# A two-step graph kernel with top-p attention on one core: a shorter threshold search, maxima inside the fallback look, and other places for the adjacency units

## What was changed

The second step's search begins at exp(-0.8) of the mean probability instead of 0.1 of it, has six coarse trials instead of seven, and the first three of them instead of two use only the five leading candidates of each run. In the second step the maxima of the next pair are no longer all taken ahead of the branch: without the look they are taken before the settling, with it one follows each operation of the look, up to 38 per tile, two follow each operation of the flag reduction, and the rest come after. The first pair's exponentials move ahead of the first body and those of the second pair into it. The first body has two R units instead of three, and the second step's bodies have six times three and six times four.

```diff
--- before.py
+++ after.py
@@ -29,15 +29,18 @@
     assert STEPS == 2 and NT % 2 == 0
 
 
-    LOG_RANGE = float(np.log(NP / DROP) + 0.1)
+
+
+    LEAST_SHARE = [DROP, float(np.exp(-0.8))]
+    LOG_RANGE = [float(np.log(NP / f) + 0.1) for f in LEAST_SHARE]
     RUN = [13 * P // 8, P // 4]
     NRUN = [NP // r for r in RUN]
     NC = [8 * n for n in NRUN]
-    COARSE = [6, 7]
+    COARSE = [6, 6]
     FINE = [0, 3]
 
-    FIRST, RANKS = 2, 5
-    FACT = [float(np.exp(LOG_RANGE / 2 ** (k + 1))) for k in range(max(c + f for c, f in zip(COARSE, FINE)))]
+    FIRST, RANKS = 3, 5
+    FACT = [[float(np.exp(g / 2 ** (k + 1))) for k in range(c + f)] for g, c, f in zip(LOG_RANGE, COARSE, FINE)]
     SLACK = 2e-6
     BIG = 1e30
     PARTS = 8
@@ -50,14 +53,15 @@
     K_FULL = 42
     QUARTERS = 4
     READ_BEHIND = 8
+    HELD, LAST_HELD = 38, 2
     QW = NP // QUARTERS
     HALF = [NP // 2, N - NP // 2]
 
 
 
 
-    START_R, TURN_R = 3, 8
-    STEP_R = [4, 3] * 5 + [3, 3, 0]
+    START_R, TURN_R = 2, 8
+    STEP_R = [3] * 6 + [4] * 6 + [0]
 
     EARLY = (NT - 4) // CH, (NT - 2) // CH
     assert START_R + TURN_R + sum(STEP_R) == 2 * NT
@@ -117,7 +121,9 @@
         add_unit(b, "R", 0, n)
     for c in range(NCH):
         b.emit[c] = (0, 1, c)
-    b.exps[1] = [(0, 0, k) for k in range(5)]
+    b.first_exps = [(0, 0, k) for k in range(5)]
+    for k in range(5):
+        b.exps[NCH + 2 + k] = [(0, 1, k)]
     for p in range(NPAIR):
         more = p + 2 < NPAIR
         b = new_body(True, 0, p, 0)
@@ -134,9 +140,7 @@
         else:
             for c in range(EARLY[0], EARLY[1]):
                 b.emit[NCH + c - EARLY[0]] = (1, 0, c)
-        if p == 0:
-            b.first_exps = [(0, 1, k) for k in range(5)]
-        elif p + 1 < NPAIR:
+        if 0 < p < NPAIR - 1:
             b.first_exps = [(0, p + 1, 4)]
     b = new_body(False, 1, -1, 0)
     for n in range(TURN_R):
@@ -800,13 +804,14 @@
                 def __init__(self, s, p):
                     self.s, self.p, self.n = s, p, 0
                     self.total = 2 * NRUN[s]
+                    self.limit = self.total
 
                     self.order = [((min((r + 1) * RUN[s], N) - 1) // BANK, xx, r) for r in range(NRUN[s]) for xx in range(2)]
                     self.order.sort()
 
                 def step(self, count=1):
                     for _ in range(count):
-                        if self.n == self.total:
+                        if self.n == self.limit:
                             return
                         c, xx, r = self.order[self.n]
                         if self.n == 0 or self.order[self.n - 1][0:2] != (c, xx):
@@ -822,6 +827,12 @@
                 def finish(self):
                     self.step(self.total - self.n)
 
+                def again(self):
+
+                    other = Runs(self.s, self.p)
+                    other.n = self.n
+                    return other
+
                 def chunk(self, c):
 
                     self.step(sum(1 for o in self.order if o[0] <= c) - self.n)
@@ -889,7 +900,7 @@
 
             def search(link, s, par):
                 n = NC[s]
-                C, F = COARSE[s], FINE[s]
+                C, F, fact = COARSE[s], FINE[s], FACT[s]
 
                 def c(xx):
                     return cand[:, par, xx, 0:n]
@@ -908,15 +919,15 @@
                 link.post(v.tensor_scalar(two(DROPZ), z, DROP, None, ALU.mult))
                 link.post(v.tensor_scalar(two(LEAST), z, 1e-12, None, ALU.mult))
                 link.post(v.tensor_tensor(two(BUDGET), csum[:, par, :], z, ALU.subtract))
-                link(v.tensor_scalar(two(THR), z, DROP * FACT[0] / NP, None, ALU.mult))
+                link(v.tensor_scalar(two(THR), z, LEAST_SHARE[s] * fact[0] / NP, None, ALU.mult))
                 link.post(v.tensor_tensor(two(BUDGET), two(BUDGET), two(DROPZ), ALU.add))
                 if s:
-                    trials(link, leading, leading_scratch, FACT[0:FIRST], FACT[FIRST])
+                    trials(link, leading, leading_scratch, fact[0:FIRST], fact[FIRST])
                     link.post(v.tensor_tensor(two(BUDGET), two(BUDGET), csum_low[:, par, :], ALU.add))
-                trials(link, c, scratch, FACT[FIRST if s else 0:C], FACT[C] if F else 1.0)
-                up = FACT[C - 1] / (FACT[C] if F else 1.0)
+                trials(link, c, scratch, fact[FIRST if s else 0:C], fact[C] if F else 1.0)
+                up = fact[C - 1] / (fact[C] if F else 1.0)
                 if F:
-                    link.post(v.tensor_scalar(two(COARSE_LO), two(THR), (1.0 - SLACK) / FACT[C], None, ALU.mult))
+                    link.post(v.tensor_scalar(two(COARSE_LO), two(THR), (1.0 - SLACK) / fact[C], None, ALU.mult))
                 link(v.tensor_scalar(two(S2), two(THR), up * (1.0 + SLACK), None, ALU.mult))
                 for xx in range(2):
                     link.post(below(scratch(xx), c(xx), one(S2, xx), one(LOWW, xx)))
@@ -946,8 +957,8 @@
                     def scratch(xx):
                         return junkS[:, xx, :]
 
-                    trials(link, c, scratch, FACT[C:C + F], 1.0)
-                    link(v.tensor_scalar(two(S2), two(THR), FACT[C + F - 1] * (1.0 + SLACK), None, ALU.mult))
+                    trials(link, c, scratch, fact[C:C + F], 1.0)
+                    link(v.tensor_scalar(two(S2), two(THR), fact[C + F - 1] * (1.0 + SLACK), None, ALU.mult))
                     link.post(below(scratch(0), c(0), one(S2, 0), one(LOWW, 0)))
                     link(below(scratch(1), c(1), one(S2, 1), one(LOWW, 1)))
 
@@ -1010,9 +1021,9 @@
             def load_flag(n):
                 return dve.value_load(flag_i[n:n + 1, 0:1], min_val=0, max_val=3)
 
-            def level(e, xx):
-
-                link = Chain(s_slow)
+            def level(e, xx, runs):
+
+                link = Chain(s_slow, runs, 1)
                 w, half = NP // SUB, NP // 2
                 line = junkC[:, :, :].rearrange("p x n -> p (x n)")
                 same = junkS[:, :, :].rearrange("p x n -> p (x n)")
@@ -1021,7 +1032,7 @@
                 link(v.tensor_reduce(one(COUNT, xx), junkS[:, xx, :], AX.X, ALU.add))
                 link(v.tensor_scalar(one(COUNT, xx), one(COUNT, xx), 1.0, None, ALU.max))
                 link(v.reciprocal(one(COUNT, xx), one(COUNT, xx)))
-                link(v.tensor_scalar(one(COUNT, xx), one(COUNT, xx), AIM * LOG_RANGE / 2 ** COARSE[1], 1.0, ALU.mult, ALU.add))
+                link(v.tensor_scalar(one(COUNT, xx), one(COUNT, xx), AIM * LOG_RANGE[1] / 2 ** COARSE[1], 1.0, ALU.mult, ALU.add))
                 link(v.scalar_tensor_tensor(out=one(HI, xx), in0=one(THR, xx), scalar=1.0 - SLACK, in1=one(COUNT, xx),
                                             op0=ALU.mult, op1=ALU.mult))
                 for h in range(2):
@@ -1174,7 +1185,7 @@
                     if p + 1 < NPAIR:
                         runs.step(READ_BEHIND)
                     code = load_flag(0)
-                    if p + 1 < NPAIR:
+                    if p + 1 < NPAIR and s == 0:
                         runs.finish()
 
                     def by_tile():
@@ -1205,16 +1216,36 @@
 
 
                     with dve.If(code < 1):
+                        if s and p + 1 < NPAIR:
+                            runs.again().finish()
                         settle()
                     with dve.If(code > 0):
                         if s:
+
+                            slow = [load_flag(1 + xx) for xx in range(2)]
                             for xx in range(2):
-                                with dve.If(load_flag(1 + xx) > 1):
-                                    level(e, xx)
-                            link = Chain(s_slow)
+                                share = min(HELD, runs.total - runs.n) if p + 1 < NPAIR else 0
+                                with dve.If(slow[xx] > 1):
+                                    held = runs.again() if share else None
+                                    if share:
+                                        held.limit = held.n + share
+                                    level(e, xx, held)
+                                    if share:
+                                        held.step(runs.n + share - held.n)
+                                if share:
+                                    with dve.If(slow[xx] < 2):
+                                        runs.again().step(share)
+                                    runs.n += share
+                            link = Chain(s_slow, runs if p + 1 < NPAIR else None, LAST_HELD)
                             reduce_flags(link)
+                            if p + 1 < NPAIR:
+                                runs.step(READ_BEHIND)
                             dve.wait_ge(s_slow, link.n)
+                            if p + 1 < NPAIR:
+                                runs.step(READ_BEHIND)
                             left = load_flag(0)
+                            if p + 1 < NPAIR:
+                                runs.finish()
```

## The computation

```python
def top_p_attention(X, W1, W2, W3):
    q, k = X @ W1.T @ W2.T, X @ W3.T
    probs = softmax(q @ k.T)
    idx = argsort(-probs); sp = take_along_axis(probs, idx); cs = cumsum(sp)
    mask = zeros(bool).at[rows, idx].set(cs - sp < 0.9)
    A = probs * mask
    return A / maximum(A.sum(-1), 1e-12)

R = adj + eye(N); R = R / R.sum(-1)
for n in range(2):
    A = top_p_attention(Xa, W1, W2, W3)
    Xf = R @ Xf
    Xa = A @ Xa
    Z = Z + Xf @ U1[n].T + Xa @ U2[n].T
h = layernorm(X + Z) * ln_g + ln_b
out = layernorm(x + h)
```

## Baseline

| what | value |
| --- | --- |
| time, median of 3 runs | 1511.83 us (1508.19 to 1513.77) |
| profiled execution | 1509.09 us, span 1507.3 us |
| VectorE (DVE) busy | 1345.2 us, 89% |
| TensorE (PE) matmuls busy | 1233.6 us, 82%, mean granted clock 0.916 |
| ScalarE (ACT) busy | 923.7 us, 61% |
| VectorE's share of the chain of waits | 64%, TensorE 20% |
| VectorE idle before the first and the second search | 9.72 and 9.46 us |
| first row scale of an attention pair written | 72.7 us |
| tiles that took `level`, that took `full` | 6 of 26, 0 |

### One profiled run, no edit

The page is one execution under the profiler, slowest core; times in us unless marked ns, Lnnn a source line. Parts: engine busy times, 40 slices in busy tenths (PEclk is TensorE's granted clock), DMA queues, the critical chain, the costliest instruction groups (busy, mean ns, idle before and its releaser), DMA issues.

```text
span 1507.3 us, 29809 instructions
## 1 busy us (share of the span) xinstructions
PE 1233.6 (82%) x9162; PEld 1040.8 (69%) x9162; DVE 1345.2 (89%) x7093; ACT 923.7 (61%) x1974; POOL 351.2 (23%) x584
## 2 busy tenths in 40 slices
PE   8889999999997979998996958639891966729685
PEld 4767777777795978877886857538781856628685
DVE  5779998988967989899999989999998999989994
ACT  4688788788756565656665544626763654536653
POOL 0322132122112331321223102103330223203131
PEclk9999999999998989998998988869995987959897
DMA  5100000000022522230323130302221130301230
GB/s 194 47 2 2 2 2 2 2 2 2 2 92 85 179 103 92 93 136 3 137 91 93 47 137 2 137 1 92 92 96 42 47 137 1 138 1 51 88 85 8
DMA packets 16592, 96.44 MB, mean 64 GB/s; under 512 B 1251, under 2 KB 8930, under 8 KB 9730
## 3 DMA queue, kind: packets, MB, share of 16 engines
q1 hardware_dynamic: 16384, 94.14, 17.8%
HBM read 92.43 MB, written 1.70 MB: 62 GB/s over the span
## 4 chain that ended last, share of the span: by engine, by line
DVE 64%; PE 20%; ACT 7%; issue 7%; POOL 1%; DVEq 1%; DMA 0%; SPq 0%; ACTq 0%; POOLq 0%
DVE cand L816 20%; DVE junkC L867 15%; PE bank L602 11%; DVE E L1201 6%; PE bank L581 5%; DVE E L1203 3%; ACT E L679 2%; PE bank L542 2%; DVE slots L930 2%; DVE sub L1031 2%; DVE st L877 2%; DVE junkS L867 1%; ACT blkT L704 1%; DVE st L878 1%; DVE st L875 1%
## 5 line engine op out<-in xcount | busy, mean ns | idle before, releaser
L704 ACT ACTIVATE blkT<-bank 128x512 f32<-128x512 f32 (+1 forms) x728 | 407.4, 565 | 397.2 <-PE bank L581 393.2
L602 PEld LDWEIGHTS bank<-X,blkT 128*128 128x128 f32 x2704 | 332.0, 193 | 109.6 <-ACT blkT L704 71.2
L816 DVE MAX8 cand<-E 128x8 f32<-128x32 f32 (+1 forms) x2992 | 388.6, 189 | 18.2 <-ACT E L653 17.6
L602 PE MATMUL bank<-X,blkT 128*128 128x128 f32 (+1 forms) x2704 | 378.6, 283 | 16.4 <-ACT blkT L704 15.2
L581 PE MATMUL bank<-ident,E 128*128 128x128 f32 x1144 | 187.9, 290 | 187.3 <-DVE E L1203 187.3
L867 DVE SCALAR_TENSOR_TENSOR junkC<-cand,st 128x128 f32<-128x128 f32 (+2 forms) x416 | 279.1, 679 | 2.8
L581 PEld LDWEIGHTS bank<-ident,E 128*128 128x128 f32 x1144 | 147.7, 152 | 190.4 <-DVE E L1203 189.1
L581 PE MATMUL bank<-ident,S 128*128 128x128 f32 x1560 | 240.9, 274 | 12.2 <-POOL S L439 12.2
L542 PE MATMUL bank<-kT,Q 64*128 64x512 f32 (+1 forms) x728 | 198.5, 614 | 8.2 <-ACT E L653 7.6
L602 PE MATMUL bank<-YF,blkT 128*128 128x128 f32 x1352 | 187.5, 282 | 14.8 <-ACT blkT L704 14.8
L602 PEld LDWEIGHTS bank<-YF,blkT 128*128 128x128 f32 x1352 | 166.7, 194 | 47.3 <-ACT blkT L704 34.6
(11 more groups left out here) (220 smaller groups left out, 1349.7 us busy)
## 6 DMA issues: line engine op xcount, KB each, us to landing
S<-in_adj_dram SPq DMA_DIRECT2D x50, 1663.5 KB, 7.0
S<-in_adj_dram SPq DMA_DIRECT2D x2, 1455.6 KB, 8.4
X<-in_x_dram SPq DMA_DIRECT2D x6, 256.0 KB, 4.9
out_dram<-H SPq DMA_DIRECT2D x1, 1408.0 KB
S<-in_adj_dram SPq DMA_DIRECT2D x2, 194.9 KB, 9.5
u_in<-in_L_gnn_U_dram SPq DMA_DIRECT2D x4, 64.0 KB, 9.6
out_dram<-H SPq DMA_DIRECT2D x1, 128.0 KB
w_in<-in_L_gnn_W_dram SPq DMA_DIRECT2D x2, 32.0 KB, 2.1
```

The lines of the kernel that those rows point to most:

```text
L602: m = pe.matmul(bank[int(u.acc)][:, 0:width], blkT[:, slot, b * P:(b + 1) * P], rhs[:, j, 0:width], start=(j == 0), stop=(j == NT - 1))
L704: act.activation(blkT[:, slot, 0:w], BLK[early][slot][:, 0:w], ACT.Copy).then_inc(blk_done, 1)
L816: v.max(cand[:, par, xx, 8 * r:8 * r + 8], E[where_e[self.s, self.p]][:, xx, r * w:min((r + 1) * w, N)]).then_inc(s_max, 1)
```

## Measured

Run time went down by 3.2%.

The kernel after takes 1462.13 us (median of four runs, 1459.34 to 1465.32) against 1510.01 us: a ratio of 0.9681, 95% interval 0.9651 to 0.9711, or 48 us less. The profiled execution took 1459.34 us, its span is 1457.6 us.

What follows compares the result with a forecast made beforehand. The prediction took VectorE to bound the second step. Search -38, maxima hidden in the look -27, lost branch cover +5, start -8 and further looks +9 summed to -59 us: 1453 us, range 1427 to 1490.

Steps and rivals of the forecast that it cites:

- a cut in its search reaches the end: Second step: VectorE bounds it, so fewer search sums give -44 us over 13 pairs, counted as -38 for TensorE's little room.
- the wider window sends half a tile more into the look: Second step's search: a coarse window 1.7 times as wide may overflow its slots, half a look at 18 us, +9 us.
- The way to the other side: Second step: wider windows send six further tiles into the look, +108 us instead of +9, ending near 1552 us; slower 0.09.
- some 50 of the 91 remaining maxima hide in the look: Pairs with a look: maxima lie in the shadow of small operations and flag load, about 4.5 us for six pairs, -27 us.
- pairs without the look lose 5 us of cover for their branch: Second step, pairs without a look: the branch loses its cover, +5 us.
- the front gains 8 us: Start: one adjacency unit leaves and VectorE's 9.46 us wait before the second search mostly goes, -8 us.
- the unit taken from the front comes back in the second step beside VectorE's work: Second step: the adjacency unit removed from the start returns beside VectorE's work; no separate cost was given.
- TensorE leaves little room in pairs with four units: Second step: TensorE at 89 to 91% limits the search's gain in such pairs, so -38 us is counted instead of -44.
- search -38 expected: Second step: the shorter search's net saving on VectorE, 3.4 us 13 times, -44 us, counted as -38.
- look and branches: Second step: maxima hidden in the look, -27 us, and cover lost for the branch in pairs without one, +5 us.
- units and start: Start: one adjacency unit leaves the front and returns in the second step beside VectorE's work, -8 us.
- further looks: Second step: the wider coarse window sends more tiles into the look, half a look at 18 us in the mean, +9 us.

## Review

### Why the prediction was right, and where it was wrong

The main cause of the 48 us is the shorter search. VectorE bounds the second step (135 of 140 us busy), each search was cut by 3.0 us, and the kernel before with nothing but the new search took 1479.67 us against 1513.28: 33 us by the ratio. Putting the maxima back ahead of the look cost the changed kernel 14 us, and putting all adjacency units and first exponentials back cost it nothing (ratio 0.9682 against 0.9681). 33, 14 and 0 make 47 of the 48.

- *That VectorE bounds the second step and a cut in its search reaches the end, for 38 us after some allowance for TensorE.* It did: with the new search alone the last row scale came 37.6 us sooner (1479.7 to 1442.1), and the kernel ended 33 us sooner, because the stretch from there to the end, which VectorE does not bound, grew by 6.6 us (27.6 to 34.2).
- *That the wider window sends half a tile more into the look, for 9 us.* It sent none; six looks before and six after. The way to the other side, six more looks, did not come near.
- *That some 50 of the 91 remaining maxima hide in the look, for 4.5 us a pair and 27 in all.* The mechanism is right and the term was twice too large: 14 us by the run, some 3 us for each of five pairs and nothing for the first. At the first look only 49 maxima were left behind the flag, where the bulk at a later one had 103, and none of them ran between its operations; the 3.9 us by which that pair came later cost nothing, as without them the next search waits 3.64 us for exponentials instead of 0.49. The other five lost part of the shadow to jumps that the sum left out: VectorE sits idle for about 19.7 us at the jumps of the six looks, against 11.5 with all maxima put back ahead of the branch, and the difference lies where the maxima meant for a tile that isn't looked at now stand behind a jump of their own.
- *That pairs without the look lose 5 us of cover for their branch.* They lost nothing (11.0 us from flag to settling before, 10.9 after). The cover itself is in doubt: at looks at a pair's first tile VectorE sat idle for 1.6 us with 16 maxima queued ahead of the branch, and for 1.3 to 1.9 us with all of them.
- *That the front gains 8 us.* It gained 11.2, as the wait of 9.46 us before the second search shrank to 0.41 and that of 9.72 before the first to 7.70.
- *That the unit taken from the front comes back in the second step beside VectorE's work.* This step failed. The unit landed in the last body with four, and the end of the kernel, from the last row scale on, grew from 27.6 to 45.9 us. Before, TensorE waited there for VectorE; after, VectorE's last tile waits for TensorE and the normalisation. Waits of the end before, then after (us in total, times, longest us):

```profile
PE bank L581 <- DVE E L1203: 7.9, 1, 7.9
...
PE bank L602 <- ACT blkT L704: 3.6, 1, 3.6
```

```profile
DVE H L1291 <- PE bank L606: 26.7, 1, 26.7
...
PE bank L606 <- ACT blkT L708: 9.7, 1, 9.7
```

The chain of waits of the kernel after at that place (start us, us, what):

```profile
1415.26 2.25 PE bank L606 x20
1417.63 0.22 issue
1417.86 0.88 ACT H L760 x2
1418.80 0.73 POOL H L499
...
1425.49 0.88 ACT H L760 x2
1426.60 1.08 issue
1427.88 0.49 ACT blkT L708
1428.51 0.55 PE bank L606
```

The last row scale stands at 1411.7 us, but TensorE works at the fourth unit until 1417.5, the normalisation of the finished rows passes between ScalarE and GpSimd until 1426.4, and only then is the first block of the last pair emptied. With that one unit moved to an earlier body the kernel took 1447.15 us, 17 us below the change (by ratios to the kernel before, 0.957 against 0.9681). Some 7 to 8 of the 18.3 us would have come in any case, since VectorE reaches the end sooner: with the new search alone that stretch took 34.2 us, and with the units and first exponentials put back 35.5.

- *That TensorE leaves little room in pairs with four units.* It does: with the new search alone two early searches waited 2.8 us each for their exponentials, where none of the two waited before, and in the changed kernel with four and three units in turn the exponentials come 2.9 us late after an early body of four, and the early searches begin 68 and 64 us apart. The prediction didn't see that threes first avoid this: they began 64.7 us apart, and with a last body of three in both, four and three in turn took 1454.39 us against 1447.15.

Term by term, as the runs have it: search -38 expected, -33 measured; look and branches -27 + 5 = -22 expected, -14 measured; units and start -8 expected, 0 measured; further looks +9 expected, 0 measured. The sum of -59 us became -47, and -48 is what the change itself gave. That the forecast came so near is in part luck: three terms were too large, by 5, 8 and 8 us, and the 9 us set against them for looks that never came took back nearly half of it.

### What to carry to other kernels

When the engine that bounds the middle is made faster, count the end separately: there another engine finishes, and what is moved "beside" the bound must not land in the last body. Work moved from ahead of a branch into a chain behind it can bring jumps of its own, one for each case in which the chain isn't run; each left the engine idle here for up to some microseconds, which a sum of operations doesn't show. A chain of waits that switches engines doesn't by itself show a new bound; the busy share of the stretch, and a run with the one part alone, do.

### What the runs showed of the hardware

The same operation of VectorE took longer where GpSimd worked beside it. Both engines in the kernel after, in order of time, during a search:

```profile
1121.74 0.75 DVE L878 SCALAR_TENSOR_TENSOR junkC<-cand,st 128x520 f32<-128x520 f32 x1
...
1122.64 0.72 POOL L499 TENSOR_TENSOR H<-H,gb 128x256 f32<-128x256 f32 x1 [2.60 <-ACT H L760]
1122.73 0.65 DVE L889 SCALAR_TENSOR_TENSOR st<-st 128x2 f32<-128x2 f32 x1
1123.42 1.31 DVE L878 SCALAR_TENSOR_TENSOR junkC<-cand,st 128x520 f32<-128x520 f32 x1
1123.44 0.73 POOL L500 TENSOR_TENSOR H<-H,gb 128x256 f32<-128x256 f32 x1
1124.25 1.02 POOL L501 TENSOR_TENSOR H<-H,X 128x256 f32<-128x256 f32 x1
...
1124.66 0.64 DVE L886 TENSOR_SCALAR st<-st 128x2 f32<-128x2 f32 x1
```

The sum over 520 took 1.31 us instead of 0.75, and operations on two elements 0.65 and 0.64 us instead of the usual 0.16. One and the same pair's search took 39.7 us in the kernel after (1120.3 to 1160.0) and 37.7 with one adjacency unit moved from the last body with units to an earlier one (1120.5 to 1158.2); its sums over 64 slots took 371 ns in the mean in the one and 269 in the other. So where the units stand also moves GpSimd's work against VectorE's, a likely part of the 5.9 us that the five pairs with a look gained by that move (427.8 to 421.9). The Trainium skill says in "SBUF — State Buffer", section "SBUF: two separate sides", that the pair of ports which the two engines share is an exclusive lock and no split of bandwidth: between a VectorE operation with two inputs in SBUF, or in a mode that uses both ports, and one of GpSimd, whichever starts first has it for the whole instruction while the other blocks. The trace agrees as far as it goes: the stretched operation at 1122.73 ends at 1123.38, as GpSimd's of 1122.64 does at 1123.36, and the one at 1124.66 ends at 1125.30, as GpSimd's of 1124.25 does at 1125.27.

The idle time at a jump into the look or to a bulk of maxima was also not expected in its size: 1.6 to 5.8 us at seven of eight places in the kernel after, with nothing that the profile names, the first the longest. That it is the fetching of the code was not tried.
